# Edge weights and gather indices inside the gathers' blocks, and id loads beside the clearing of buffers

### What is the reference?

```python
row, col = (edge_index[0], edge_index[1])
deg_row = jax.ops.segment_sum(ones_e, row, num_segments=n)
deg_col = jax.ops.segment_sum(ones_e, col, num_segments=n)
norm = dri[row] * dci[col] * edge_weight          # layer 0, d ** (-0.5) of both degrees
agg = jax.ops.segment_sum(norm[:, None] * x[row], col, num_segments=n)
...
agg = agg / jnp.maximum(deg, 1.0)[:, None]        # layer 2, a mean
...
norm = deg_inv_sqrt[row] * deg_inv_sqrt[col]      # layer 3 (LightGCN), both out-degrees
...
x = _layernorm(x + layer(x, ...), axis=-1)        # after each layer
```

### Which lines change?

The waits of SyncE and VectorE on the clears in the head are lowered from nine to two and three clears; the four clears of `carry_in` move behind GpSimd's other fills. The block of the edge weights becomes a function that hands out its VectorE and ScalarE parts; level 0's gather block runs them ahead of its own stages on these engines, and level 5's does the same with the light weights. The operations are the same ones; each part of VectorE ends with a wait for its last results.

```diff
             @block.sync
             def _(sp):
-                sp.wait_ge(filled, 5 + US)
+                sp.wait_ge(filled, 2)
                 for a, s in enumerate((src, dst)):
                     sp.dma_start(ids_i[:, a, 0, :], s[0:HB * P].rearrange("(t p) -> t p", p=P)).then_inc(ids_in, 16)
...
                 sp.wait_ge(split_out, 16)
+                sp.wait_ge(filled, 5)
                 sp.dma_start(bias3[0:3].rearrange("k b d -> k (b d)"), bias_dram).then_inc(split_in, 16)
...
                 pool.memset(bias3[:, :, :], 0.0).then_inc(filled, 1)
-                for j in range(US):
-                    pool.memset(carry_in[j][:, :, :], 0.0).then_inc(filled, 1)
                 pool.memset(ones_sq[:, :], 1.0).then_inc(pool_done, 1)
...
                 pool.memset(eps_t[:, 1:2], EPS * EPS).then_inc(pool_done, 1)
+                for j in range(US):
+                    pool.memset(carry_in[j][:, :, :], 0.0).then_inc(filled, 1)
...
-                dve.wait_ge(filled, 5 + US)
+                dve.wait_ge(filled, 3)
                 dve.tensor_tensor(same[:, :, 1:P], ids_f[:, 1, :, 1:P], ids_f[:, 1, :, 0:P - 1], ALU.is_equal
                                   ).then_inc(runs, 1)
...
-        with ExitStack() as ctx:
-            sem = phase_semaphores(nc, ctx, "")
-
-            v, a = sem("wt_dve"), sem("wt_act")
...
-            block = ctx.enter_context(nc.Block())
...
+        prologues = {0: edge_weights, 5: light_weights}
         for level in range(6):
             if level in BESIDE:
-                gather_beside_dense(nc, locals(), level, weights[level], tables[level])
+                gather_beside_dense(nc, locals(), level, weights[level], tables[level], prologues.get(level))
             else:
                 relational_beside_dense(nc, locals(), level, tables[level], dst_tables[level])
             update_rows(nc, locals(), level, dst_tables)
-            if level == 4:
-                light_weights(nc, locals())
...
+def edge_weights(nc, env, ctx, sem):
...
+    def vector(dve):
+        dve.tensor_tensor(tmp[:, 0, :], out_src, in_deg[:, :], ALU.mult).then_inc(v, 1)
...
+        dve.tensor_copy(idx_lvl[:, :], first_src).then_inc(v, 1)
+        dve.wait_ge(a, 2)
+        dve.tensor_tensor(w_gcn[:, :], tmp[:, 0, :], wP[:, :], ALU.mult).then_inc(v, 1)
+        dve.wait_ge(v, 22)
+
+    def scalar(act):
+        act.wait_ge(v, 1)
+        act.activation(tmp[:, 0, :], tmp[:, 0, :], ACT.Ln).then_inc(a, 1)
+        act.wait_ge(a, 1)
+        act.activation(tmp[:, 0, :], tmp[:, 0, :], ACT.Exp, scale=-0.5).then_inc(a, 1)
+
+    return vector, scalar
+
+
+def light_weights(nc, env, ctx, sem):
...
+    def vector(dve):
+        dve.tensor_scalar(w_light[:, :], info[:, 1, :, 2], 1.0, None, ALU.max).then_inc(v, 1)
+        dve.wait_ge(v, 1)
+        dve.tensor_tensor(tmp[:, 1, :], info[:, 0, :, 2], w_light[:, :], ALU.mult).then_inc(v, 1)
+        dve.wait_ge(a, 2)
...
+        weigh_first = prologue(nc, env, ctx, sem) if prologue else None
         block = ctx.enter_context(nc.Block())
...
         @block.vector
         def _(dve):
+            if weigh_first:
+                weigh_first[0](dve)
+
             def body(stage, it, j):
...
         @block.scalar
         def _(act):
+            if weigh_first:
+                weigh_first[1](act)
+
             def body(stage, it, j):
```

More of the change, by code:

```diff
@@ L1167, in gnn_kernel @@
             update_rows(nc, locals(), level, dst_tables)
-            if level == 4:
-                light_weights(nc, locals())
-def light_weights(nc, env):
-    info, tmp, w_light = env["info"], env["tmp"], env["w_light"]
[L1175 to L1191, removed]
@@ L1194, in gather_beside_dense @@
-def gather_beside_dense(nc, env, level, weight, table):
+def edge_weights(nc, env, ctx, sem):
+    (starts, in_deg, tmp, w_mean, edge_no, info, dstP, idx_out, idx_lvl, w_gcn, wP, ET, HI, EP) = (
+        env[k] for k in ("starts", "in_deg", "tmp", "w_mean", "edge_no", "info", "dstP",
+                         "idx_out", "idx_lvl", "w_gcn", "wP", "ET", "HI", "EP"))
+    v, a = sem("wt_dve"), sem("wt_act")
+    SEVENTH = 2 ** 16 // G + 1
+    assert all(t * SEVENTH >> 16 == t // G and t * SEVENTH < 2 ** 24 for t in range(ET))
+    at_i = ctx.enter_context(nc.sbuf_tensor("at_i", [P, 3, ET], I32))
+    at_f = ctx.enter_context(nc.sbuf_tensor("at_f", [P, 2, ET], F32))
+    out_src, in_src, first_src = info[:, 0, :, 2], info[:, 0, :, 1], info[:, 0, :, 0]
+    def vector(dve):
+        dve.tensor_tensor(tmp[:, 0, :], out_src, in_deg[:, :], ALU.mult).then_inc(v, 1)
+        dve.reciprocal(w_mean[:, :], in_deg[:, :]).then_inc(v, 1)
+        dve.tensor_scalar(starts[:, :], starts[:, :], -float(4 * HI * LO), float(4 * HI * LO), ALU.mult,
+                          ALU.add).then_inc(v, 1)
+        dve.tensor_scalar(tmp[:, 2, :], in_src, 0.5, None, ALU.is_gt).then_inc(v, 1)
+        dve.tensor_scalar(edge_no[:, :], edge_no[:, :], float(EP), None, ALU.add).then_inc(v, 1)
+        dve.tensor_copy(at_i[:, 0, :], first_src).then_inc(v, 1)
+        dve.wait_ge(v, 6)
+        dve.tensor_tensor(starts[:, :], starts[:, :], dstP[:, :], ALU.add).then_inc(v, 1)
+        dve.tensor_scalar(at_i[:, 1, :], at_i[:, 0, :], P - 1, None, ALU.bitwise_and).then_inc(v, 1)
+        dve.tensor_scalar(at_i[:, 2, :], at_i[:, 0, :], P.bit_length() - 1, None, ALU.logical_shift_right
+                          ).then_inc(v, 1)
+        dve.wait_ge(v, 9)
+        dve.tensor_copy(idx_out[:, :], starts[:, :]).then_inc(v, 1)
+        dve.tensor_copy(at_f[:, :, :], at_i[:, 1:3, :]).then_inc(v, 1)
+        dve.wait_ge(v, 11)
+        dve.scalar_tensor_tensor(out=first_src, in0=at_f[:, 0, :], scalar=float(G), in1=at_f[:, 1, :],
+                                 op0=ALU.mult, op1=ALU.add).then_inc(v, 1)
+        dve.tensor_scalar(at_f[:, 1, :], at_f[:, 1, :], float(SEVENTH), None, ALU.mult).then_inc(v, 1)
+        dve.wait_ge(v, 13)
+        dve.tensor_copy(at_i[:, 0, :], at_f[:, 1, :]).then_inc(v, 1)
+        dve.wait_ge(v, 14)
+        dve.tensor_scalar(at_i[:, 0, :], at_i[:, 0, :], 16, None, ALU.logical_shift_right).then_inc(v, 1)
+        dve.wait_ge(v, 15)
+        dve.tensor_copy(at_f[:, 0, :], at_i[:, 0, :]).then_inc(v, 1)
+        dve.wait_ge(v, 16)
+        dve.scalar_tensor_tensor(out=first_src, in0=at_f[:, 0, :], scalar=float(GW - G), in1=first_src,
+                                 op0=ALU.mult, op1=ALU.add).then_inc(v, 1)
+        dve.wait_ge(v, 17)
+        dve.tensor_tensor(first_src, first_src, edge_no[:, :], ALU.subtract).then_inc(v, 1)
+        dve.wait_ge(v, 18)
+        dve.tensor_tensor(first_src, first_src, tmp[:, 2, :], ALU.mult).then_inc(v, 1)
+        dve.wait_ge(v, 19)
+        dve.tensor_tensor(first_src, first_src, edge_no[:, :], ALU.add).then_inc(v, 1)
+        dve.wait_ge(v, 20)
+        dve.tensor_copy(idx_lvl[:, :], first_src).then_inc(v, 1)
[8 more added lines that the diff above has]
+    return vector, scalar
@@ new lines, in light_weights, with scalar @@
+def light_weights(nc, env, ctx, sem):
+    info, tmp, w_light = env["info"], env["tmp"], env["w_light"]
+    v, a = sem("light_dve"), sem("light_act")
+    def vector(dve):
[3 more added lines that the diff above has]
+        dve.wait_ge(a, 2)
+    def scalar(act):
+        act.wait_ge(v, 2)
+        act.activation(tmp[:, 1, :], tmp[:, 1, :], ACT.Ln).then_inc(a, 1)
+        act.wait_ge(a, 1)
+        act.activation(w_light[:, :], tmp[:, 1, :], ACT.Exp, scale=-0.5).then_inc(a, 1)
+    return vector, scalar
@@ L1197, in gather_beside_dense @@
+def gather_beside_dense(nc, env, level, weight, table, prologue=None):
     buf, extra, psum, idx_lvl, ends = (env[k] for k in ("buf", "extra", "psum", "idx_lvl", "ends"))
```

### What does the profiler show before the change?

One profiled execution on the slowest core, in us unless ns is written; L12 is line 12 of the kernel. 1 busy time (PEld: TensorE's weight loads), 2 busy tenths in 40 slices (PEclk: granted clock), 3 DMA queues, 4 the chain that ended last, 5 costly groups with the idle time before them and its releaser, 6 DMA issues. The chain is left out here.

```text
span 4053.2 us, 67802 instructions
## 1 busy us (share of the span) xinstructions
PE 3230.6 (80%) x24692; PEld 2877.2 (71%) x24692; DVE 2817.3 (70%) x3601; ACT 2416.0 (60%) x3788; POOL 2331.1 (58%) x2097
## 2 busy tenths in 40 slices
PE   5967899958878699687899669979799877898552
PEld 5956777747768688587798558866688776887452
DVE  6957788848867588587455768872288866888431
ACT  0036899837757588576465248864488734888210
POOL 5774677747733677022765637715377262773476
PEclk8978999979989899899899889999899988999766
DMA  2343677558766465474786865528556396553541
GB/s 70 100 148 102 206 248 253 210 179 286 268 224 239 160 194 178 146 254 169 229 258 213 276 222 179 191 100 272 197 178 197 105 338 244 180 189 126 175 152 53
DMA packets 310956, 780.76 MB, mean 193 GB/s; under 512 B 73823, under 2 KB 102705, under 8 KB 310712
## 3 DMA queue, kind: packets, MB, share of 16 engines
q1 hardware_dynamic: 245112, 667.11, 46.6%
q0 software_dynamic: 62720, 101.20, 10.5%
q10 hardware_dynamic: 2880, 9.18, 0.6%
HBM read 467.64 MB, written 312.10 MB: 192 GB/s over the span
## 5 line engine op out<-in xcount | busy, mean ns | idle before, releaser
L1307 POOL DMA_INDIRECT ring<-level,idx_lvl x784 | 866.0, 1105 | 454.0 <-issue 237.4
L425 DVE TENSOR_REDUCE small<-buf 128x7 f32<-128x896 f32 x560 | 602.6, 1082 | 368.6 <-ACT buf L358 335.3
L291 PEld LDWEIGHTS psum<-center,buf 128*128 128x128 f32 x5880 | 716.9, 200 | 154.7 <-issue 82.0
L291 PE MATMUL psum<-center,buf 128*128 128x128 f32 x5880 | 753.8, 286 | 91.5 <-ACT buf L353 72.4
L282 PE MATMUL psum<-ident,buf 128*128 128x128 f32 x4312 | 581.8, 282 | 246.2 <-DMA buf<-in_x_dram 88.6
L282 PEld LDWEIGHTS psum<-ident,buf 128*128 128x128 f32 x4312 | 492.2, 145 | 302.1 <-issue 104.4
L386 ACT ACTIVATE buf<-psum,cols 128x896 f32<-128x896 f32 x560 | 596.1, 1098 | 85.8 <-PE psum L282 85.7
L358 ACT ACTIVATE buf<-psum 128x896 f32<-128x896 f32 x420 | 383.4, 916 | 250.8 <-PE psum L291 249.2
L419 DVE TENSOR_TENSOR buf<-psum,small 128x896 f32<-128x896 f32 x448 | 479.7, 1082 | 36.7 <-ACT small L378 35.5
L1936 DVE TENSOR_TENSOR buf<-psum,extra 128x896 f32<-128x896 f32 x168 | 182.5, 1086 | 257.5 <-PE psum L1811 139.6
L1781 POOL DMA_INDIRECT info<-node,idx_node x196 | 187.0, 954 | 266.6 <-POOLq L197 207.8
(11 more groups left out here) (207 smaller groups left out, 6279.4 us busy)
## 6 DMA issues: line engine op xcount, KB each, us to landing
level<-buf SPq DMA_DIRECT2D x280, 448.0 KB, 3.6
extra<-sums SPq DMA_DIRECT2D x168, 448.0 KB
buf<-level SPq DMA_DIRECT2D x168, 448.0 KB
sums<-extra SPq DMA_DIRECT2D x140, 448.0 KB, 6.2
buf<-in_x_dram SPq DMA_DIRECT2D x112, 448.0 KB, 5.4
out_dram<-buf SPq DMA_DIRECT2D x112, 448.0 KB, 2.5
extra<-match SPq DMA_DIRECT2D x105, 448.0 KB
ring<-match SPq DMA_DIRECT2D x35, 448.0 KB
```

The costliest lines, as they stand in the source:

```text
L291: mm = pe.matmul(ps(j)[:, at], B(j, k)[:, at], m, start=not bias, stop=not bias or last_of_bank(t))
L425: step(dve.tensor_reduce(small[:, j, 4 if last else 0, :], wide(B(j, 5 if last and not source else 2)), AX_X, ALU.add))
L1307: pool.indirect_dma_start(out=rows[n % IN][:, k * P:(k + 1) * P], out_offset=None, in_=table, in_offset=bass.IndirectOffsetOnAxis(ap=idx_l ...
```

### How fast was the old version?

| | |
|---|---|
| time, median of three runs | 4056.12 us (4045.48 to 4060.19) |
| time of the profiled execution | 4054.86 us |
| its span in the trace | 4053.2 us |
| PE busy | 3230.6 us, 80% |
| DVE busy | 2817.3 us, 70% |
| ACT busy | 2416.0 us, 60% |
| POOL busy | 2331.1 us, 58% |
| DMA | 193 GB/s in the mean |

### What was expected?

The prediction saw serial stretches where one engine works and the others wait, in the head and two small blocks shut by barriers: 6.75 + 8.85 + 2.4 = 18.0 us off 4056.12, so 4038 us, 8 times in 10 between 4029 and 4047.

### What happened to the run time?

New time over old: 0.9952, so close to no change.

The changed kernel takes 4036.39 us in the median of five runs (4032.9 to 4040.25) against 4056.12: a ratio of 0.9952, 95% interval 0.9939 to 0.9964, so 19.5 us less, between 14.6 and 24.7. The profiled execution took 4036.39 us, its span is 4034.7 us, 18.5 less than before. Busy times hardly moved: PE 3233.6 us, DVE 2817.7, ACT 2415.0, POOL 2326.2.

What follows compares the result with a forecast made beforehand.

Steps and rivals of the forecast that it cites:

- The head: Head: first load of the ids goes at 1.80 us instead of 8.55, so the chain moves forward by 6.75 us.
- The edge weights: Edge weights' block: all 8.85 us go, since VectorE's own work in the next block comes 11.15 us after the first load.
- The other side: Level 0: VectorE's chain at half speed (15.6 us), 4.4 us late in each of four slots, head's gain lost; 4062 us.
- The light weights: Block of the light weights: hidden in the next block like the edge weights, 2.4 us less.
- the matmuls' clock after shorter pauses: Around both small blocks, where the clock was 0.50: a shorter pause could give a few us more.

### Why was the prediction right, and where it was off?

The main cause of the outcome: three stretches in which all engines but one or two stood still were taken out of the serial path. At the barriers of the two profiles the head gave 6.6 us, the block of the edge weights 8.9 (from 849.2 to 858.1 before, now none) and the block of the light weights 2.3 (from 3414.3 to 3416.6, now none): 17.8 us in all. The time fell by 19.5 us, between 14.6 and 24.7.

That the sum and the time agree so closely is in part luck. Of the 18.5 us between the two profiles, 14.1 were there when level 0 ended. Blocks that the change does not touch then gave 5.2, the light weights' block 2.3, and level 5 and what follows it took 3.1 back.

**The head.** The step was that the first load of the ids would go 6.75 us sooner and take the rest of the head with it. It went 6.79 us sooner, at 1.76 us, and VectorE's first operation on the ids came 6.51 sooner, at 12.31. The 0.28 us between them went into the issue of one small load, 2.14 us before and 2.42 after. That each microsecond of the head counts at the end was argued and needed a test, since the two smaller runs on it were too blunt: with the head's change alone the kernel took 4050.87 us, 4.5 us less than before (0.4 to 8.1; in its profile a level 0 of 312.7 us, 4.1 longer than before, hid most of the lead), and with only the head undone 4036.87, which is the time of the changed kernel. With the first load held back by 25.5 us against the changed kernel (old order, and the large clears done four times), the ratio to the kernel before rose from 0.9952 to 1.0010, some 23.5 us. In the profile of that run the head's end was 26.5 us late, the second block added 8.2 us by slower comparisons on VectorE, and the end was 33.1 us late. So in this profile nearly all of the head's delay is still there at the end; how much of the 23.5 us at the median is the head's, between some 15 us and all, stays open.

**The edge weights.** The step was that all 8.85 us go, because VectorE's chain would end before VectorE's first own work in level 0. The chain, 8.16 us alone, took 8.50 beside the gathers and ended 1.97 us before ScalarE had that work ready; level 0 took 308.7 us with the chain inside and 308.6 without. With only this block moved the kernel took 4044.61 us, 9.7 us less than before (5.7 to 13.8). That the overlap gives it, not the missing barrier, was shown by letting the loads and gathers of level 0 wait for the chain's end: the level took 8.5 us more, 317.2 us, and the kernel 4044.05 us.

**The other side.** The strongest way to a slower kernel was a chain at half its speed beside the gathers, whose lateness would be paid again in each of the level's first four slots (the four sets of buffers that its groups of rows take in turn). The trace shows little of the first half: two casts slowed most, from 0.26 to 0.41 us and from 0.33 to 0.45, and the whole chain took 0.34 us more. "SBUF — State Buffer" of the Trainium skill (section "Who interferes with whom") says that casts can enter modes of VectorE that contend with GpSimd for a shared port, and that a product or difference of two SBUF tiles contends only with GpSimd's reads. The trace agrees in part: those two casts, each begun some 0.6 us into a gather, slowed, the chain's four other casts did not (within 0.01 us), and the difference on the same tile took 0.50 us before and 0.51 after. The second half is refuted: with VectorE's first own work made 15.1 us late by operations whose results nobody uses, level 0 took 15.7 us more (324.4 us) and the kernel 4052.96 us. One lateness is paid once; but within the scatter of level 0 it is paid in full, so the trace shows no more slack for the chain than the 1.97 us.

**The light weights.** The step was 2.4 us; the block that went was 2.3 us between its barriers. Level 5 then took 357.4 us at a granted clock of 0.93 against 355.5 at 0.95 before, so in this pair of profiles most of it came back there. Other profiles with the light weights inside have 355.8 to 357.6 us for level 5, without them 355.3 to 355.7. What this part is worth at the end, between 0 and 2 us by these traces, stays open; no run moved it alone.

**What stays open.** With both blocks moved and the head as it was, the kernel took 17.8 us less than before (12.6 to 23.5), while the lengths of the blocks add up to 11.2; 4043 us had been expected, and 4036.87 came. Its profile is 20.8 us shorter than that of before and shows where the excess lies: 1.1 us in the head, 2.7 in the second block, 1.9 in level 0 and 5.7 in level 3, while the other stretches give some 2 back. None of these has an operation less, and level 3 took 358.5 us before at a granted clock of 0.93, 352.8 in that run at 0.95, and 357.4 in another kernel with both blocks moved. So this excess looks like scatter between executions, in part that of the matmuls' clock; what makes up all of it was not shown.

**The range.** The forecast was 18.0 us less, 4038 us, 8 times in 10 between 4029 and 4047; measured were 4036.39. A few us more from the matmuls' clock after shorter pauses had been held possible; level 0, which now has no pause of 8.9 us ahead of it, took the same time, so it did not show there.

### What carries over to other kernels?

A small block between two barriers can cost its whole length, whatever its engines' share of busy time, as the 8.9 us of the edge weights did here; look for stretches in which one engine works and no transfer runs, and ask what that engine does first in the next block. Here work that fitted ahead of that was free, and what did not fit was paid about microsecond for microsecond: 8.5 us fitted into 10.5, and 15.1 us of lateness cost 15.7. A first load should wait for the clears of its own target only.

### What did the runs show of the hardware?

Level 3 runs the same 2216 matmuls in every kernel. In eight profiles it took 357.4 to 358.5 us at a mean granted clock of 0.93, and 352.8 to 355.9 at 0.95 (1.00 is the upper of TensorE's two levels, 2.4 GHz). In the medians, scatter of this size hid effects of 5 us in 4000; the barriers of the trace gave them at once where the edit acts.

A small VectorE operation beside a gather that GpSimd issues can take twice as long when it begins a little later. In the second block of the changed kernel, 128x256 comparisons that began 0.56 us into a gather took 0.27 us. With the head made 25 us longer they began 0.60 to 0.64 us into it and took 0.51 to 0.53. Gathers then followed one another every 1.4 us instead of every 1.3, the same meeting came with nearly every gather, and the comparisons took 8 us more in all. What put the two engines into the other step was not shown. Lengthening one stretch to make its effect visible can thus change another.
